# Local attention: the squares for the LayerNorm sums from GpSimd to VectorE, and the first pair's maxima one projection tile earlier

**Trace summary.** The page is one execution under the profiler, slowest core; times in us unless marked ns, Lnnn a source line. Parts: engine busy times, 40 slices in busy tenths (PEclk is TensorE's granted clock), DMA queues, the critical chain, the costliest instruction groups (busy, mean ns, idle before and its releaser), DMA issues.

```text
span 2270.8 us, 31870 instructions; the slowest of 8 cores (2264.8 to 2270.8 us)
## 1 busy us (share of the span) xinstructions
PE 2032.6 (90%) x10960; PEld 823.7 (36%) x10960; DVE 940.6 (41%) x1322; ACT 911.2 (40%) x1301; POOL 670.9 (30%) x973
## 2 busy tenths in 40 slices
PE   3997989899898887899999999887878999999995
PEld 1442323232343332344444444333323444444442
DVE  0313342413587656422432211676564223434226
ACT  0124666877676645421122120675464211222100
POOL 1022111100264456422131100454574421324203
PEclk8998999999998999999999999998999999999998
DMA  9140010100621200276204430203001893048302
GB/s 182 49 61 15 1 38 1 38 1 1 131 75 17 40 1 1 35 117 116 38 23 79 75 47 9 48 19 57 1 1 20 138 159 62 1 84 151 77 5 74
DMA packets 65449, 118.53 MB, mean 52 GB/s; under 512 B 7420, under 2 KB 9596, under 8 KB 65296
## 3 DMA queue, kind: packets, MB, share of 16 engines
q0 software_dynamic: 46576, 82.85, 23.4%
q1 hardware_dynamic: 18720, 33.65, 4.7%
HBM read 173.79 MB, written 16.78 MB: 84 GB/s over the span
## 4 chain that ended last, share of the span: by engine, by line
PE 74%; ACT 6%; issue 6%; DVE 6%; POOL 4%; DMA 2%; SPq 1%; DVEq 0%; ACTq 0%; POOLq 0%
PE PS L1424 14%; PE PS L1368 13%; PE PS L1370 13%; PE PS L400 5%; PE PS L704 3%; PE PS L380 3%; PE PS L305 3%; PE PS L313 3%; PE PS L926 3%; PE PS L247 2%; PE PS L241 2%; ACT AR L1269 2%; PE PS L737 2%; ACT AR L570 2%; DMA XT<-xt 2%
## 5 line engine op out<-in xcount | busy, mean ns | idle before, releaser
L1368 PE MATMUL PS<-AR 128*128 128x512 bf16 (+1 forms) x1408 | 538.1, 382 | 5.3 <-DVE AR L1477 5.3
L1370 PE MATMUL PS<-AR 128*128 128x512 bf16 (+1 forms) x1408 | 537.6, 382 | 0.0
L1477 DVE SCALAR_TENSOR_TENSOR AR<-PS,FBIA,AR 128x512 bf16<-128x512 f32 (+1 forms) x176 | 131.9, 750 | 480.8 <-ACT AR L1449 480.8
L1424 PE MATMUL PS<-AR 128*128 128x512 bf16 (+1 forms) x1408 | 318.8, 380 | 7.5 <-DVE AR L1477 7.5
L570 ACT ACTIVATE AR<-PS 128x1024 bf16<-128x1024 f32 (+1 forms) x320 | 270.5, 902 | 125.7 <-PE PS L380 124.0
L1449 ACT ACTIVATE AR<-PS,FBIA 128x512 bf16<-128x512 f32 (+1 forms) x176 | 120.7, 687 | 486.6 <-PE PS L1370 486.5
L1601 POOL DMA_DIRECT2D AR<-fw1p x176 | 94.6, 545 | 441.7 <-PE PS L1370 440.8
L1269 ACT ACTIVATE AR<-PS 128x1024 bf16<-128x1024 f32 x144 | 144.1, 1000 | 165.8 <-PE PS L1174 164.7
L1424 PEld LDWEIGHTS PS<-AR 128*128 128x128 bf16 (+1 forms) x1408 | 134.1, 98 | 193.8 <-issue 44.9
L1368 PEld LDWEIGHTS PS<-AR 128*128 128x128 bf16 (+1 forms) x1408 | 138.8, 99 | 177.4 <-issue 14.7
L1370 PEld LDWEIGHTS PS<-AR 128*128 128x128 bf16 (+1 forms) x1408 | 138.8, 99 | 167.2 <-issue 4.3
(11 more groups left out here) (142 smaller groups left out, 2610.5 us busy)
## 6 DMA issues: line engine op xcount, KB each, us to landing
AR<-fw1p POOLq DMA_DIRECT2D x176, 256.0 KB, 4.9
AR<-fw POOLq DMA_DIRECT2D x42, 256.0 KB, 6.1
XT<-xt SPq DMA_DIRECT2D x32, 256.0 KB, 20.9
xin_spill<-XT SPq DMA_DIRECT2D x32, 256.0 KB, 3.6
AR<-rot SPq DMA_DIRECT2D x32, 256.0 KB, 4.0
XT<-xin_spill POOLq DMA_DIRECT2D x32, 256.0 KB, 8.6
out_xt<-XT SPq DMA_DIRECT2D x32, 256.0 KB, 2.3
AR<-wkvT POOLq DMA_DIRECT2D x16, 256.0 KB, 26.1
```

Source lines behind the costliest of these rows:

```text
L1368: pe.matmul(out=bank(e, ch, 0, 512, 0, hcs), lhsT=e.w1(c, 0)[:, dc * 128:dc * 128 + hcs], rhs=e.h2n(ch, dc), start=(dc == 0), stop=(dc == ...
L1370: i = pe.matmul(out=bank(e, 2 + ch, 0, 512, 0, hcs), lhsT=e.w1(c, 1)[:, dc * 128:dc * 128 + hcs], rhs=e.h2n(ch, dc), start=(dc == 0), stop ...
L1424: i = pe.matmul(out=bank(e, 4 + j % 2), lhsT=e.w2(c)[0:HCS[c], j % 8 * 128:j % 8 * 128 + 128], rhs=e.u(c)[0:HCS[c], j // 8 * 512:j // 8 * ...
L1477: dve.scalar_tensor_tensor(out=e.u(c)[0:hcs, ch * 512:(ch + 1) * 512], in0=bank(e, ch, 0, 512, 0, hcs), scalar=e.B1A(l, c)[0:hcs, 0:1], in ...
```

**Starting point.**

| what | before |
|---|---|
| time, median of 3 runs | 2272.47 us (2271.87 to 2291.52) |
| the profiled execution's own time | 2272.36 us |
| its span on the slowest core | 2270.8 us |
| busy, TensorE / VectorE / ScalarE / GpSimd | 90% / 41% / 40% / 30% of the span |
| granted clock, slowest core | 0.961 |
| attention of the first layer | from about 728 to 935 us |
| there, from 740 to 920 us: VectorE busy | 112.5 of 180 us |

**Reference program.**

```python
def _layer(x, wqkv, qs, ksc, wo, lg, lb, w1, b1, w2, b2):
    h = shift_token(x)
    q, k, v = jnp.split(h @ wqkv, 3, axis=-1)
    q, k = rotary_xpos(l2norm(q) * qs, l2norm(k) * ksc)     # 8 heads of 64
    o = local_attention(q, k, v)                            # own window of 512 and the one before
    x = x + o @ wo
    h = shift_token(x)
    mu, var = h.mean(-1), h.var(-1)
    h = (h - mu) / jnp.sqrt(var + 1e-05) * lg + lb
    a, g = jnp.split(h @ w1 + b1, 2, axis=-1)
    return x + (a * gelu(g)) @ w2 + b2
```

**Patch.** GpSimd still casts; VectorE squares what was cast one step before, behind its units of that step. The first pair's maxima and their row are done in projection tiles 27 to 31; the row, which stood at the head of the attention, is now in tile 31, and it uses bank 6. For that the v matmuls of the last chunk end one tile earlier, and the units behind it change banks. Apart from this, the bias columns of layer 1 move by one, so that they no longer share a column with layer 0.

```diff
-    e.B1A = lambda l, c: fbia[:, 52 + l * 43 + c: 53 + l * 43 + c]
-    e.B1G = lambda l, c: fbia[:, 52 + l * 43 + 22 + c: 53 + l * 43 + 22 + c]
+    e.B1A = lambda l, c: fbia[:, 52 + l * 44 + c: 53 + l * 44 + c]
+    e.B1G = lambda l, c: fbia[:, 74 + l * 44 + c: 75 + l * 44 + c]
...
     if c == 3:
-        return range(8 * t, 8 * t + 8) if t < 4 else range(0)
+        return range(32 * min(3, t) // 3, 32 * min(3, t + 1) // 3)
...
             if i % 8 == 7:
                 act_p_v(act, e, l, k // 8 * 4 + i // 8)
+        for u in early_units(k):
+            act_unit(act, e, l, u)
...
 def unit_bank(j):
-    return 6 if j < 4 or j % 2 else 2
+    return 6 if j < 5 or j % 2 == 0 else 2
...
 def unit_before(j):
-    return j - 2 if j > 4 else j - 1 if 0 < j < 4 else None
+    return j - 2 if j > 5 else j - 1 if 0 < j < 5 else None
...
 def early_units(k):
-    return max_units(0)[k - 28:k - 27] if k > 27 else []
+    return max_units(0)[k - 27:k - 26] if k > 26 else []
...
 def pe_attention(pe, e, l):
-    pe_unit(pe, e, l, ("row", 0, 0, 0))
...
             dve_unit(dve, e, l, u)
+        c, dcs = casts_at(*FSTEPS[s - 1]) if s > 0 else (0, ())
+        for dc in dcs:
+            fa_square(dve, e, l, c, dc)
...
 def act_attention(act, e, l):
-    act_unit(act, e, l, ("row", 0, 0, 0))
...
             fa_cast(pool, e, l, c, dc)
-            fa_square(pool, e, l, c, dc)
```

More of the change, by code:

```diff
@@ L1811, in _host_fb @@
         b1g[0:HID] = b1[HID:]
-        fb[:, 52 + l * 43: 52 + l * 43 + 22] = b1a.reshape(22, 128).T
-        fb[:, 52 + l * 43 + 22: 52 + l * 43 + 44] = b1g.reshape(22, 128).T
+        fb[:, 52 + l * 44: 74 + l * 44] = b1a.reshape(22, 128).T
+        fb[:, 74 + l * 44: 96 + l * 44] = b1g.reshape(22, 128).T
     return fb
```

**Forecast.** GpSimd's queue was taken to set the pace in local attention where other work stands ahead of the masks TensorE needs. The sum was 2272.5 - 14 (mask waits) - 2 (hand-over) = 2256.5, predicted as 2257 us, range 2244 to 2270.

**After the run.** The kernel now needs 1.1% less time.

The changed kernel takes 2250.2 us (median of 4 runs, 2247.3 to 2252.4), against 2272.2 us for the kernel before: 22 us less, a ratio of the medians of 0.9903. The ratio of the executions is 0.9886, with a 95% interval of 0.984 to 0.9933; it counts one of the four executions of the kernel before that took 2291.5 us, where the other three took 2271.5 to 2272.5.

A forecast was written before the change was run, and what follows sets the result against it.

The forecast's parts named there:

- 33 us of waits for masks: Local attention, steps that also cast and square: TensorE waits 33 us for GpSimd's masks, 14 us of it won, by estimate.
- The term that was mis-sized: Attention steps with casts and squares: moving squares off GpSimd's queue wins 14 us of TensorE's waits for masks.
- The hand-over from projection to attention: Projection's end: first pair's last maximum, 1.23 us, moved one tile forward leaves the chain; about 1 us a layer, 2 in all.
- A square: LayerNorm input squares in the attention: 1.04 us each on GpSimd, 0.426 us on VectorE, there 13.6 us in all.
- The way to the slower side: Attention: VectorE, waiting for GpSimd's casts, delays the maxima; the 33 us return, squares add 13.6 us, giving 2286 us.

**Why the prediction was right, and where its terms were off.**

The forecast was 2257 us (2244 to 2270) against a measured 2250.2, and its mechanism held, though it counted 16 us where 22 were won: the squares stood ahead of the masks in GpSimd's in-order queue, and TensorE waited for the masks. This is the main cause of the 22 us. With the squares alone moved to VectorE the kernel took 2247.7 us, the whole gain. With as many operations of a square's size put back in the squares' place, and the squares left on VectorE, it took 2285 us; with the same operations placed one pair later, in gaps between masks, 2252 us. The forecast gave a change within 1% a chance of 0.71, and faster by over 1% one of 0.25; the measured one lies on that border, 0.97% by the medians and 1.14% (0.7 to 1.6) by the ratio 0.9886.

Point by point:

- Of the 33 us of waits for masks, 14 us were counted as won. The waits for masks fell by 22.8 us (33.0 to 10.2). The prediction had placed all 33 us in the steps with casts and squares; by the traces of one core 24.9 us stood in the pairs concerned (pairs 8 and 12 of each layer, which have the casts, and 9 and 13 behind them), and 1.9 are left there. The idle time of TensorE in these pairs fell by less, 15.2 us (32.3 to 17.1), since other waits took part of the place: those for the row copy of ScalarE rose from 1.7 to 4.8 us, and those for VectorE from 1.9 to 6.7, each up to 0.8 us long. As a figure for idle time, 14 us was near; it was an estimate without a working, so this is in part luck.
- The term that was mis-sized: the sum counted a wait as its own length only. Behind a wait of 3.54 us the matmuls ran at the lower of TensorE's two clocks, 1.2 GHz: the granted clock was 0.50 of 2.4 GHz for the next 6.7 us, and a group took 0.64 us that takes 0.41 us at the higher clock. Over that pair of heads the granted clock was 0.85, and 1.00 in the changed kernel. In the pairs concerned TensorE's busy time fell by 6.8 us with the same matmuls, 110.0 to 103.2 us. With it the term is 22.0 us, not 14. The Trainium skill (TensorE: Matmul & The Clock Gate, part 1) says that TensorE idles at 1.2 GHz and returns to 2.4 GHz only with activity; by that rule an idle stretch that brings the clock down costs more than itself, and the trace agrees.
- The hand-over from projection to attention was counted with 2 us. It brought nothing and cost a little: from the first projection matmul to the second pair after the first, 271.0 us before and 270.9 us after, both layers added, and with this part alone the kernel was slower by a ratio of 1.002 (1.001 to 1.003). The last maximum did leave the chain, but it went into the tile before, and the last rotation product on VectorE hardly moved. In the first layer on one core it started 113.5 us after the first projection matmul before the change (724.78 against 611.3) and 114.0 us after it (724.32 against 610.3); by the median of the 8 cores it came 0.6 us later there and 0.7 us sooner in the second layer, and with this part alone 0.2 and 0.7 us later. The next pair's maxima still stand behind it in VectorE's queue. VectorE after the change, by its timeline: the last maximum of the first pair, the last tile's rotary product, the last rotation product and the first maxima of the next pair:

```profile
719.96 1.21 DVE L1001 TENSOR_REDUCE AR<-PS 128x2 f32<-128x1024 f32 x1
...
723.65 0.75 DVE L827 SCALAR_TENSOR_TENSOR AR<-PS,FBIA,AR 128x512 f32<-128x512 f32 x1
724.32 0.68 DVE L797 TENSOR_TENSOR AR<-PS,AR 128x512 f32<-128x512 f32 x1
...
727.63 1.01 DVE L1001 TENSOR_REDUCE AR<-PS 128x2 f32<-128x256 f32 x2
```

- The first exponential of an attention comes 0.7 and 1.8 us sooner (medians of the two layers), but the time is given back at the next wait: in the first layer TensorE, which waited 0.49 us for VectorE ahead of the next pair's third maximum, now waits 2.33 us there. Alone this part made the kernel slower by some 4 us (2275.8 against 2271.9 us at the medians), and without it, with the squares alone moved, the kernel is 2.5 us faster than the changed one (2247.7 against 2250.2). Why is not settled; the lengths of the stages, taken over all cores, account for about 2 of the 4 us and for nearly all of the 2.5 us.
- A square was counted with 0.426 us of VectorE. In the attention it took 0.653 us on average, so 20.9 us for the 32 squares and not 13.6; the 0.426 us came from a stage in which GpSimd had little to do. No cost of it can be read apart, and the pairs concerned became shorter all the same. Whether the squares are behind the longer waits for VectorE in these pairs (1.9 to 6.7 us, above) was not tested.
- The way to the slower side, VectorE held up by late casts, did not happen in the changed kernel, since GpSimd without the squares casts in time: VectorE never sat idle ahead of a square there. It did happen when a like load was put back in front of the masks, with the squares on VectorE (2285 us): VectorE then stood up to 3.63 us at a square whose cast was late, and TensorE's waits for its maxima rose from 1.6 to 12.2 us.

**What to carry to other kernels.**

An engine that runs its program in order should do the work that another engine waits for before any work that nobody needs soon; look at what stands ahead of the awaited instruction, not at the engine's busy share. Price a long wait of TensorE (up to 3.5 us here) with the slower matmuls behind it: here 6.8 us of clock came with 15.2 us of idle time. And moving one instruction of a chain one step forward pays only if the last link of that chain then starts earlier; read that start in both traces.

**What was not expected of the hardware.**

In the changed kernel, on the core of the timelines, a square of 128x512 bf16 on VectorE took 410 to 1526 ns in the first attention, with a mean of 653, where GpSimd worked beside it, and 424 to 426 ns in the MLP, where GpSimd was busy 2.2 and 8.4 of 25 us in the two layers. Not every square in the attention was stretched: some took 0.41 to 0.43 us though a mask or a cast ran during part of them. GpSimd's own operations were stretched at the same time. In the changed kernel's timeline of GpSimd, while four squares ran on VectorE from 815.96 to 818.4 us:

```profile
816.80 0.82 POOL L1057 CAST AR<-XT 128x511 bf16<-128x511 f32 x1
817.58 1.12 POOL L1304 TENSOR_SCALAR_AFFINE_SELECT AR<-AR 128x256 bf16<-128x256 bf16 x2
818.66 0.18 POOL L1057 CAST AR<-CSTF 128x1 bf16<-128x1 f32 x1
818.78 0.61 POOL L1057 CAST AR<-XT 128x511 bf16<-128x511 f32 x1
```

The cast of 0.61 us took 0.82, and the masks of 0.77 us took 1.12. The Trainium skill (GPSIMD Engine Reference, section 1, Specifications) says that GpSimd shares its SBUF interfaces with VectorE and contends with VectorE instructions that have two SBUF inputs. A square is such an instruction, and the trace agrees; that the shared interface is the cause was not tested by itself.
